# Attention and routing stage of a two-layer kernel: small operands moved to PSUM, four engines' orders replaced

**Profiler page.** How to read it: one execution, slowest core, us unless ns; L and a number is a source line. 1 busy time by engine, 2 the same in 40 slices (tenths; PEclk the granted TensorE clock), 3 DMA queues, 4 the chain that set the end, 5 groups by cost and what they waited for, 6 DMA issues and landing times. The chain is left out here.

```text
span 2340.5 us, 26290 instructions
## 1 busy us (share of the span) xinstructions
PE 1751.4 (75%) x6264; PEld 963.2 (41%) x6264; DVE 1526.8 (65%) x1984; ACT 1158.2 (49%) x1467; POOL 1511.5 (65%) x978
## 2 busy tenths in 40 slices
PE   7956766518992473488888889879879878878888
PEld 7845544306871131134334334343343343333344
DVE  4657788721111558867978867877867877778720
ACT  1444422204431664267577567568468567555322
POOL 1235887770005298879789779779779777877710
PEclk9979887758995785599999999999999989989989
DMA  2500100114451266746566566566557565666400
GB/s 70 200 1 10 44 29 32 53 38 173 158 177 49 91 202 212 239 168 225 190 203 221 194 205 215 170 219 214 186 188 224 182 215 188 205 214 233 181 14 9
DMA packets 119088, 353.42 MB, mean 151 GB/s; under 512 B 17057, under 2 KB 33881, under 8 KB 118688
## 3 DMA queue, kind: packets, MB, share of 16 engines
q1 hardware_dynamic: 110752, 336.02, 42.5%
q0 software_dynamic: 8192, 15.89, 2.2%
HBM read 309.63 MB, written 43.12 MB: 151 GB/s over the span
## 5 line engine op out<-in xcount | busy, mean ns | idle before, releaser
L1580 POOL TENSOR_TENSOR m_h<-m_h,m_Cs 128x1024 f32<-128x1024 f32 x256 | 606.1, 2373 | 184.4 <-POOLq L1579 163.3
L1355 DVE TENSOR_TENSOR_SCAN m_h<-m_dA,ps 128x1024 f32<-128x1024 f32 x256 | 585.2, 2286 | 101.8 <-DVEq L1352 81.0
L1640 PE MATMUL ps<-m_h,const 128*128 128x512 f32 x512 | 270.3, 659 | 101.7 <-PEq L1638 101.7
L1343 DVE TENSOR_TENSOR ps<-m_Bs,ps 128x1024 f32<-128x1024 f32 x256 | 313.6, 1225 | 47.3 <-DVEq L1339 40.1
L1192 ACT ACTIVATE m_dA<-m_delta,m_rate 128x1024 f32<-128x1024 f32 x256 | 282.0, 1141 | 57.0 <-ACTq L1189 53.5
L1586 POOL TENSOR_TENSOR m_h<-m_h 128x1024 f32<-128x1024 f32 x128 | 302.6, 2364 | 10.0
L1537 POOL DMA_INDIRECT m_got<-slot_outs,m_slots x128 | 123.9, 968 | 230.4 <-POOLq L1535 189.8
L1720 PE MATMUL ps<-m_hb,wmf 128*128 128x512 f32 x448 | 224.5, 654 | 44.9 <-PEq L1627 40.8
L1720 PE MATMUL ps<-m_ha,wmf 128*128 128x512 f32 x448 | 199.3, 595 | 12.3 <-PEq L1627 9.4
L1640 PEld LDWEIGHTS ps<-m_h,const 128*128 128x128 f32 x512 | 103.9, 210 | 251.0 <-issue 250.9
L1203 ACT ACT_TABLE_LOAD x96 | 123.2, 1283 | 159.6 <-ACTq L1202 158.7
(11 more groups left out here) (237 smaller groups left out, 2926.5 us busy)
## 6 DMA issues: line engine op xcount, KB each, us to landing
m_Bs<-bc_rows SPq DMA_DIRECT2D x256, 512.0 KB, 4.9
m_Cs<-bc_rows SPq DMA_DIRECT2D x256, 512.0 KB, 4.1
slot_rows<-a_zeros SPq DMA_DIRECT2D x20, 512.0 KB, 7.5
e_xe<-slot_rows SPq DMA_DIRECT2D x16, 640.0 KB, 3.8
slot_outs<-e_ye SPq DMA_DIRECT2D x32, 320.0 KB, 2.2
a_x<-x_dram SPq DMA_DIRECT2D x8, 512.0 KB, 4.8
x_res<-X SPq DMA_DIRECT2D x8, 512.0 KB, 2.7
e_we<-moe_dram SPq DMA_DIRECT2D x16, 256.0 KB, 2.7
```

The lines of the kernel that those rows point to most:

```text
L1343: product = nc.vector.tensor_tensor(dBx, Bs[u % RB][:], dxp, ALU.mult)
L1355: nc.vector.tensor_tensor_scan(h[u % 4][:], dA[u % RA][:], dBx, 0.0, ALU.mult, ALU.add)._wait_ge(v_product, 1).then_inc(v_scan, 1)
L1580: product = nc.gpsimd.tensor_tensor(h[u % 4][:], h[u % 4][:], Cs[u % RB][:], ALU.mult)
L1640: mm = nc.tensor.matmul(acc[:, col[c]], ident, h[u % 4][:, col[c]], start=False, stop=n == NS - 1)
```

**Starting point.**

| | before |
|---|---|
| time, median of 3 runs | 2334.15 us (2333.06 to 2339.89) |
| profiled execution, its own time | 2342.34 us |
| its span | 2340.5 us |
| TensorE (PE) busy | 1751.4 us (75%) |
| VectorE (DVE) busy | 1526.8 us (65%) |
| ScalarE (ACT) busy | 1158.2 us (49%) |
| GpSimd (POOL) busy | 1511.5 us (65%) |

**Computes.**

```python
ln1 = _layernorm(hidden_states, ln1_weight, ln1_bias)
qkv = jnp.einsum('sbh,oh->sbo', ln1, qkv_weight)
...
scores = jnp.einsum('qbhd,kbhd->bhqk', q, k) * scale          # 16 heads of 8
scores = jnp.where(causal, scores, jnp.asarray(-1e+30, dtype))
attn = jax.nn.softmax(scores, axis=-1)
attn_out = jnp.einsum('bhqk,kbhd->qbhd', attn, v).reshape(S_, B_, H_)
proj_out = jnp.einsum('sbh,oh->sbo', attn_out, proj_weight)
hidden_after_attn = hidden_states + proj_out
ln2 = _layernorm(hidden_after_attn, ln2_weight, ln2_bias).reshape(-1, H_)
probs = jax.nn.softmax(ln2 @ router_weight.T, axis=-1)
top_p, top_i = jax.lax.top_k(probs, TOP_K)
...
pos = (jnp.cumsum(onehot, axis=0) * onehot).sum(-1) - 1
keep = pos < cap
buf = buf.at[exp_idx, pos_c].add(ln2[tok] * keep[:, None].astype(dtype))   # rows scattered to the experts
```

**Change tried.** The scores' maximum (smax), the sum of the router's exponentials and its inverse (lsum) and the two largest shares (pk) lie in PSUM instead of SBUF. The small PSUM tiles are spread anew over two banks, so that the logits, the places and the largest shares share one, and the scratch tile "largest" no longer lies over "placed". The router's matmuls (RT) of a group wait until RB of the group before is done, where they waited for its LM. All four lists and the bank pairs are replaced; in them GpSimd makes 9 of the 36 score products instead of 15 and VectorE 27 instead of 21 (0.0, 1.0, 4.1, 7.0, 7.1 and 7.2 go over, 3.2 and 3.3 are swapped), and two copies of queries for GpSimd (QE.1, QE.7) are gone from ScalarE. The lists of TensorE and ScalarE and the bank pairs are left out here.

```diff
             z1, zT1, zTa, zT2 = pb("z1", [P, GT, D]), pb("zT1", [P, GN]), pb("zTa", [P, GN]), pb("zT2", [P, GN])
             Q, qk, qd, av = pb("Q", [P, GN], 2), pb("qk", [P, GN], RQ), pb("qd", [P, GN], 2), pb("av", [P, GN], RV)
             score, attn = pb("score", [P, SEQ, GT * HEADS]), pb("attn", [P, SEQ, GT * HEADS], 2)
-            smax, ssum = pb("smax", [P, GT * HEADS]), pb("ssum", [P, GT * HEADS])
+            ssum = pb("ssum", [P, GT * HEADS])
             att, H = pb("att", [P, GT, D]), pb("H", [P, GT, D])
             mv = pb("mv", [P, GT, 2], 2)
             ve, rs, nm = pb("ve", [P, GT], 2), pb("rs", [P, GT], 2), pb("nm", [P, GT], 2)
-            lg, lmax, lsum, first_of = pb("lg", [P, GT, EXP]), pb("lmax", [P, GT]), pb("lsum", [P, GT]), pb("first_of", [P, GT])
+            lg, lmax, first_of = pb("lg", [P, GT, EXP]), pb("lmax", [P, GT]), pb("first_of", [P, GT])
...
-            rowf, pk, from_row = pb("rowf", [P, 2, TILES]), pb("pk", [P, 2, TILES]), sb("b_from_row", [P, TILES, 2], U32, ph)
+            rowf, from_row = pb("rowf", [P, 2, TILES]), sb("b_from_row", [P, TILES, 2], U32, ph)
...
-            VECTOR_C = ("X.0 X.1 X.2 X.3 S.0.0 SM.0 SB.0 SS.0 X.4 AT.0 X.5 D.1.1 S.1.0 SM.1 HA.0 SB.1 XF.0 SS.1 D.2.0 AT.1 "
-                        "S.2.1 S.2.2 SM.2 X.6 LM.0 SB.2 RA.0 SS.2 RB.0 HA.1 AT.2 XF.1 D.3.2 S.3.0 S.3.1 S.3.3 SM.3 HA.2 SB.3 "
-                        "XF.2 LM.1 SS.3 RA.1 D.4.2 RB.1 D.4.3 AT.3 LM.2 D.4.4 RA.2 X.7 RB.2 S.4.0 S.4.1 SM.4 HA.3 SB.4 XF.3 "
-                        "D.5.0 D.5.1 D.5.2 D.5.3 D.5.4 D.5.5 SS.4 SM.5 SB.5 D.6.3 LM.3 D.6.4 AT.4 RA.3 D.6.5 D.6.6 RB.3 S.6.0 "
-                        "S.6.1 S.6.2 SS.5 SM.6 AT.5 SB.6 HA.4 D.7.3 XF.4 D.7.4 D.7.5 D.7.6 D.7.7 S.7.0 S.7.1 S.7.2 SS.6 SM.7 "
-                        "AT.6 SB.7 LM.4 HA.5 RA.4 XF.5 SS.7 RB.4 HA.6 AT.7 LM.5 XF.6 RA.5 HA.7 RB.5 LM.6 XF.7 RA.6 LM.7 RB.6 "
-                        "RA.7 RB.7").split()
-            GPSIMD_C = ("R1.0 R1.1 R1.2 Q.0.0 R1.3 V.0.0 R1.4 Q.1.0 R2.0 V.1.0 V.1.1 Q.2.1 Q.2.2 R1.5 V.2.0 V.2.1 V.2.2 "
-                        "SC.0.0 Q.3.0 Q.3.1 R2.1 Q.3.3 SC.0.1 SC.0.2 SC.0.3 SC.0.4 R2.2 V.3.0 V.3.1 V.3.2 Q.4.0 Q.4.1 V.3.3 "
-                        "SC.0.5 SC.0.6 SC.0.7 R1.6 SC.1.0 SC.1.1 SC.1.2 SC.1.3 SC.1.4 SC.1.5 SC.1.6 SC.1.7 R1.7 SC.2.0 R2.3 "
-                        "SC.2.1 V.4.0 V.4.1 V.4.2 SC.2.2 V.4.3 Q.6.0 Q.6.1 Q.6.2 V.4.4 V.5.0 V.5.1 V.5.2 V.5.3 V.5.4 SC.2.3 "
-                        "V.5.5 SC.2.4 SC.2.5 SC.2.6 SC.2.7 SC.3.0 SC.3.1 SC.3.2 Q.7.0 Q.7.1 Q.7.2 R2.4 V.6.0 V.6.1 V.6.2 "
-                        "SC.3.3 V.6.3 V.6.4 V.6.5 V.6.6 SC.3.4 SC.3.5 SC.3.6 V.7.0 V.7.1 V.7.2 R2.5 V.7.3 V.7.4 V.7.5 V.7.6 "
-                        "V.7.7 SC.3.7 SC.4.0 SC.4.1 R2.6 SC.4.2 SC.4.3 SC.4.4 SC.4.5 SC.4.6 SC.4.7 R2.7 SC.5.0 SC.5.1 SC.5.2 "
-                        "SC.5.3 SC.5.4 SC.5.5 SC.5.6 SC.5.7 SC.6.0 SC.6.1 SC.6.2 SC.6.3 SC.6.4 SC.6.5 SC.6.6 SC.6.7 SC.7.0 "
-                        "SC.7.1 SC.7.2 SC.7.3 SC.7.4 SC.7.5 SC.7.6 SC.7.7").split()
...
+            VECTOR_C = ("X.0 X.1 X.2 D.0.0 X.3 SM.0 SB.0 D.1.0 SS.0 X.4 D.1.1 SM.1 AT.0 SB.1 D.2.0 X.5 S.2.1 HA.0 S.2.2 SM.2 "
+                        "XF.0 SB.2 SS.1 AT.1 X.6 S.3.0 S.3.1 SS.2 S.3.2 HA.1 D.3.3 SM.3 XF.1 AT.2 LM.0 SB.3 SS.3 RA.0 X.7 "
+                        "S.4.0 RB.0 AT.3 HA.2 LM.1 XF.2 RA.1 HA.3 RB.1 XF.3 D.4.1 LM.2 D.4.2 RA.2 D.4.3 D.4.4 SM.4 RB.2 SB.4 "
+                        "D.5.0 LM.3 D.5.1 RA.3 SS.4 RB.3 AT.4 D.5.2 D.5.3 D.5.4 HA.4 D.5.5 SM.5 XF.4 SB.5 S.6.0 S.6.1 S.6.2 "
+                        "SS.5 D.6.3 D.6.4 D.6.5 D.6.6 SM.6 LM.4 SB.6 RA.4 D.7.0 RB.4 AT.5 D.7.1 SS.6 D.7.2 D.7.3 HA.5 AT.6 "
+                        "XF.5 D.7.4 D.7.5 D.7.6 HA.6 D.7.7 SM.7 XF.6 LM.5 SB.7 SS.7 RA.5 RB.5 LM.6 AT.7 RA.6 HA.7 RB.6 XF.7 "
+                        "LM.7 RA.7 RB.7").split()
+            GPSIMD_C = ("R1.0 R1.1 R1.2 R1.3 V.0.0 R1.4 Q.2.1 V.1.0 V.1.1 Q.2.2 R2.0 R1.5 Q.3.0 Q.3.1 Q.3.2 V.2.0 V.2.1 V.2.2 "
+                        "R2.1 V.3.0 V.3.1 V.3.2 R1.6 Q.4.0 V.3.3 SC.0.0 SC.0.1 SC.0.2 R2.2 SC.0.3 SC.0.4 SC.0.5 SC.0.6 R2.3 "
+                        "SC.0.7 SC.1.0 SC.1.1 SC.1.2 SC.1.3 R1.7 SC.1.4 SC.1.5 SC.1.6 SC.1.7 SC.2.0 V.4.0 V.4.1 V.4.2 V.4.3 "
+                        "V.4.4 SC.2.1 SC.2.2 SC.2.3 SC.2.4 SC.2.5 SC.2.6 SC.2.7 Q.6.0 Q.6.1 Q.6.2 R2.4 V.5.0 V.5.1 V.5.2 "
+                        "SC.3.0 SC.3.1 SC.3.2 SC.3.3 SC.3.4 V.5.3 V.5.4 V.5.5 V.6.0 V.6.1 V.6.2 V.6.3 V.6.4 V.6.5 V.6.6 "
+                        "SC.3.5 SC.3.6 SC.3.7 SC.4.0 R2.5 SC.4.1 SC.4.2 SC.4.3 SC.4.4 SC.4.5 R2.6 SC.4.6 SC.4.7 V.7.0 V.7.1 "
+                        "V.7.2 V.7.3 V.7.4 V.7.5 V.7.6 V.7.7 SC.5.0 SC.5.1 SC.5.2 SC.5.3 SC.5.4 SC.5.5 SC.5.6 R2.7 SC.5.7 "
+                        "SC.6.0 SC.6.1 SC.6.2 SC.6.3 SC.6.4 SC.6.5 SC.6.6 SC.6.7 SC.7.0 SC.7.1 SC.7.2 SC.7.3 SC.7.4 SC.7.5 "
+                        "SC.7.6 SC.7.7").split()
...
-            logits, shares_bank = PS[1][:, 2 * BANK:2 * BANK + P], PS[1][:, 3 * BANK:4 * BANK]
-            placed, hot = shares_bank[:, 0:P], shares_bank[:, P:3 * P].rearrange("p (k t e) -> p k t e", k=2, e=EXP)
-            largest, numbers = placed.rearrange("p (t e) -> p t e", e=EXP), shares_bank[:, 3 * P:3 * P + EXP]
+            small, shares_bank = PS[1][:, 2 * BANK:3 * BANK], PS[1][:, 3 * BANK:4 * BANK]
+            logits, placed, pk = small[:, 0:P], small[:, P:2 * P], small[:, 2 * P:3 * P].rearrange("p (k t) -> p k t", k=2)
+            numbers, lsum = small[:, 3 * P:3 * P + EXP], small[:, 3 * P + EXP:3 * P + EXP + GT]
+            largest, smax = shares_bank[:, 0:P].rearrange("p (t e) -> p t e", e=EXP), shares_bank[:, 3 * P:4 * P]
+            hot = shares_bank[:, P:3 * P].rearrange("p (k t e) -> p k t e", k=2, e=EXP)
             iota = const[:, CONST["iota"]][:, None, :].to_broadcast([P, GT, EXP])
 
             with nc.Block() as block:
@@ -622,7 +625,7 @@
                             else:
                                 last.then_inc(c_S, 1)
                         elif what == "SM":
-                            own(nc.vector.tensor_reduce(smax[:], over_keys(score, s), AX, ALU.max))
+                            own(nc.vector.tensor_reduce(smax, over_keys(score, s), AX, ALU.max))
                         elif what == "SB":
                             if s >= 2:
                                 v.wait_ge(c_V, count(GPSIMD_C, "V", s - 2))
@@ -662,8 +665,8 @@
                             v.sem_inc(c_LM, 1)
                         elif what == "RA":
                             v.wait_ge(c_LE, s + 1)
-                            own(nc.vector.tensor_reduce(lsum[:], lg[:], AX, ALU.add))
-                            own(nc.vector.reciprocal(lsum[:], lsum[:]))
+                            own(nc.vector.tensor_reduce(lsum, lg[:], AX, ALU.add))
+                            own(nc.vector.reciprocal(lsum, lsum))
                             own(nc.vector.tensor_tensor(lg[:], lg[:], per_tile(lsum), ALU.mult))
                             for c in range(2):
                                 top = pk[:, c, s * GT:(s + 1) * GT]
@@ -696,7 +699,7 @@
                             v.sem_inc(c_RB, 1)
 
                     own(nc.vector.tensor_scalar(keep, rowf[:], PAST, None, ALU.is_lt))
-                    own(nc.vector.tensor_tensor(gates.rearrange("p t k -> p k t"), pk[:], keep, ALU.mult))
+                    own(nc.vector.tensor_tensor(gates.rearrange("p t k -> p k t"), pk, keep, ALU.mult))
                     own(nc.vector.tensor_tensor(rowf[:], rowf[:], keep, ALU.mult))
                     own(nc.vector.tensor_copy(from_row[:].rearrange("p t k -> p k t"), rowf[:]))
                     v.sem_inc(c_last, 1)
@@ -739,7 +742,8 @@
                         elif what == "RT":
                             pe.wait_ge(c_ZT2, s + 1)
                             if s:
-                                pe.wait_ge(c_LM, s)
+                                pe.wait_ge(c_RB, s)
                             project(logits, zT2, w["router"], EXP, c_RT)
                         elif what == "PL":
```

More of the change, by code:

```diff
@@ L383, in program @@
             c_free = [sem(f"c_free{c}") for c in range(3)]
-            TENSOR_C = ("T1.0 PK.0 PQ.0 T1.1 PV.0 T1.2 PK.1 AV.0.0 PQ.1 TA.0 PJ.0 PV.1 PK.2 PQ.2 T1.3 AV.1.0 AV.1.1 T2.0 TA.1 "
[5 rows of a table removed]
-                        "T2.7 RT.7 PL.6 PL.7").split()
-            SCALAR_C = ("N1.0 ZT1.0 N1.1 KE.0 QE.0 N1.2 ZT1.1 EX.0 VE.0 N1.3 KE.1 QE.1 ZTa.0 ZT1.2 VE.1 EX.1 KE.2 N2.0 QE.2 "
[3 rows of a table removed]
-                        "N2.7 LE.6 ZT2.7 LE.7").split()
-            VECTOR_C = ("X.0 X.1 X.2 X.3 S.0.0 SM.0 SB.0 SS.0 X.4 AT.0 X.5 D.1.1 S.1.0 SM.1 HA.0 SB.1 XF.0 SS.1 D.2.0 AT.1 "
[5 rows of a table removed]
-                        "RA.7 RB.7").split()
-            GPSIMD_C = ("R1.0 R1.1 R1.2 Q.0.0 R1.3 V.0.0 R1.4 Q.1.0 R2.0 V.1.0 V.1.1 Q.2.1 Q.2.2 R1.5 V.2.0 V.2.1 V.2.2 "
[7 rows of a table removed]
-                        "SC.7.1 SC.7.2 SC.7.3 SC.7.4 SC.7.5 SC.7.6 SC.7.7").split()
```

(12 more changed lines are left out.)

**Predicted.** The prediction took GpSimd, up to the stage's last scatter, as the bound, with VectorE second. Gains of 9 + 2 + 5 = 16 us, less 3 for new waits, gave 2321 us, range 2309 to 2333.

**Outcome.** The edit hardly moved the run time (-0.46%).

The changed kernel took 2326.05 us (median of 10 runs, 2323.17 to 2328.99) against 2338.56 us for the kernel before (10 runs, 2333.06 to 2340.39). The ratio is 0.9954, with a 95% interval of 0.9944 to 0.9965: 10.8 us less by the ratio, 12.5 by the medians.

The account below looks back on a forecast made before the run.

Parts of the forecast that it names:

- 13 us less, 2321 us: Whole kernel: 16 us of gains less 3 for new waits, 2321 us; faster given 0.74, the same 0.18, slower 0.08.
- GpSimd sets the end: Stage's end, 234 to 443 us: GpSimd busy 171.51 of 209 us, most of the rest 0.30 us between scatters.
- Six products off GpSimd: GpSimd's score products: four in the full stretch save 9.3 us, two early ones shorten first groups' chains, about 1 us each.
- The first scatters behind more products: GpSimd before 234 us: the new order fills some of 42 idle us, estimated as 5 us gained.
- Holds cost VectorE about 14 us: VectorE operations with two SBUF inputs, held during GpSimd products: PSUM operands return 5.5 us plus some five times 1.7.
- Three us for new waits: Group's logits wait for the previous group's slots, last layer norm's root stands later on GpSimd: 3 us taken off the gain.
- Rival: Late groups: routing chained through five engines, GpSimd idling about 5 us for each of five, 2345 us; slower given 0.08.

**Why the time was right and the reasons were not.**

**The main cause.** The gain comes from the place of three small operands of VectorE, not from the work taken off GpSimd. With the old orders of all engines and only the scores' maximum, the two largest shares and the inverse sum in PSUM the kernel took 2321.34 us, 0.9928 of the kernel before, about 17 us less; the same kernel with these three in SBUF took 2339.16 us, 0.9998. With the new orders and the three in SBUF nothing was left either (2336.93 us, 0.9993). The new orders with their moved products added no measurable gain: the full change, 0.9954 (0.9944 to 0.9965), stands rather behind the old orders with the operands in PSUM (0.9909 to 0.9947). In the profile of the full change GpSimd's waits for VectorE are 20.9 us less than before, but its waits for TensorE and ScalarE rose by 23.0 us, from 21.3 to 44.3.

**How an operand's place became time, in the old orders.** In the kernel before, VectorE's subtraction of the maximum read two tensors of SBUF while GpSimd was multiplying, and was held: it took 6.57 us where it needs 0.95. In the timeline of VectorE and GpSimd of the kernel before (L629 the subtraction, L469 the start of a layer norm's root, L492 the products of shares and values; in brackets the idle time before and its releaser):

```profile
328.88 6.57 DVE L629 TENSOR_TENSOR b_attn<-b_score,b_smax 128x768 f32<-128x768 f32 x1
```

```profile
336.55 9.78 POOL L492 TENSOR_TENSOR b_av<-b_attn,b_V 128x1024 f32<-128x1024 f32 x5 [1.93 <-ACT b_attn L566]
```

The exponentials could start only at 335.63 us, and GpSimd stood still for 1.93 us until it had them. The second hold delayed the residual and the norm behind it, and GpSimd waited 5.35 us for that:

```profile
371.64 6.10 DVE L629 TENSOR_TENSOR b_attn<-b_score,b_smax 128x896 f32<-128x896 f32 x1 [0.34 <-DVEq L575]
```

```profile
382.12 0.24 POOL L469 TENSOR_SCALAR b_nm<-b_mv 128x8 f32<-128x8 f32 x1 [5.35 <-DVEq L586]
```

GpSimd itself caused the hold that it then paid for. With the maximum in PSUM the same subtraction took 0.95 us in the midst of GpSimd's products, and with that one operand alone moved, in the old orders, the kernel was 10.8 us faster (0.9954).

**In the new orders** it went another way. There no subtraction was held, even with the maximum in SBUF. The holds fell on the routing: on the multiply of the shares by the inverse sum (L670) and on the equality test, in which each share is compared with the largest (L674). With the new orders and the three operands in SBUF, the routing of one group and what waited for it (L754 is TensorE's count of the places, L762 its sums of GpSimd's products, L495 such a product):

```profile
434.88 2.88 DVE L670 TENSOR_TENSOR b_lg<-b_lg,b_lsum 128x128 f32<-128x128 f32 x1
```

```profile
438.34 1.62 DVE L674 TENSOR_TENSOR ps<-b_lg,b_pk 128x128 f32<-128x128 f32 x1
442.31 1.88 DVE L674 TENSOR_TENSOR ps<-b_lg,b_pk 128x128 f32<-128x128 f32 x1
```

```profile
446.86 0.79 PE L754 MATMUL ps<-b_marked,const 128*128 128x128 f32 x2 [3.44 <-DVEq L687]
```

```profile
451.66 1.96 POOL L495 TENSOR_TENSOR b_av<-b_attn,b_V 128x1024 f32<-128x1024 f32 x1 [5.66 <-PE ps L762]
```

The count waited 3.44 us for VectorE, the next sums stand behind it in TensorE's list, and GpSimd's last product of shares and values waited 5.66 us for those. In the full change the same multiply took 0.29 us (at 431.72), the equality tests 0.29 and 0.30, and the last product followed the one before it without a wait: it ended at 445.54 us instead of 453.62.

The Trainium skill, "SBUF — State Buffer", section "Who interferes with whom", says that a VectorE instruction with two SBUF inputs contends with a GpSimd instruction that reads SBUF, and one with at most one does not, outside certain modes. This case agrees: 6.57 and 0.95 us for one subtraction beside GpSimd's products. It also names copies and casts among those that can contend, under conditions; the traces agree, as copies of 0.18 us took 1.56 and casts of 0.18 up to 2.01.

**Point by point.**

- *13 us less, 2321 us.* Measured: 10.8 us less by the ratio, 2326 us, inside the range of 2309 to 2333.
- *GpSimd sets the end; what it does not use is mostly the 0.30 us between scatters.* Failed in what was drawn from it. From 234 to 443 us GpSimd was idle for 37.5 us; 19.6 of them stood before scatters without a releaser, mostly 0.30 us at a time, but 9.6 were waits for VectorE, and with the three operands in PSUM, in the old orders, none of these was left. In the whole stage 38.1 of its 98.6 idle us were of the first kind and 35.0 were waits for VectorE, which fell to 22.9. An engine 82% busy over a stretch was read as full, when the waits in it could be listed by releaser.
- *Six products off GpSimd are 9 + 2 us off the path.* Failed as the main term. The whole change took 16.3 us of busy time off GpSimd, but its idle time rose by 4.4 and the stage fell by 11.9. In the old orders with the operands in PSUM, four moved products took 8.7 us off GpSimd and the stage grew by 1.2, as GpSimd's waits for VectorE rose from 22.9 to 31.0. Only inside the new orders did they count: put back there, the stage grew by 4.5 us and the time by about 7.
- *The first scatters behind more products fill 5 us of idle time.* Failed as a gain. Before 234 us GpSimd was indeed busy longer, 41.90 us instead of 37.87. But the first scatter moved from 233.94 to 257.02 us, the idle time ahead of it rose from 41.9 to 47.6 us, and over the whole stage GpSimd was idle 4.4 us longer.
- *Holds cost VectorE about 14 us, off the path.* The mechanism was right; size and place were not. The row given for "no hold" with an operand in PSUM, a product of 1.22 us at 382.23, could not show it, as GpSimd was between two runs of products (376.77 to 384.87); the 0.95 us of the old orders beside a running product do. The subtraction, the shares' multiply and the equality test gave back 23.6 us (10.6, 4.8 and 8.2), where 14 were counted: a second long subtraction and the equality test had been left out. The 10.6 us are not PSUM's alone, as the new orders gave them back with the maximum in SBUF too. And 6.9 us of new holds appeared in a scan, a copy and a cast that still go from SBUF to SBUF. VectorE's busy time in the stage fell by 9.0 us although it took on six products.
- *Three us for new waits, of the router's matmuls for the slots of the group before and of the last layer norm's root.* Size and place were wrong: what GpSimd waited anew were the 23.0 us for TensorE and ScalarE.
- *Rival: the longer wait of the router's matmuls chains the late groups and costs 5 us each.* It did not. In the old orders that wait, with the operands in SBUF, came to 0.9998. In the changed kernel VectorE waited 12.4 us for logits, 9.8 of them once: there TensorE was waiting for the last norm, whose root began at 464.18 us, and the slots of the group before were ready before it (466.16 against 466.96). GpSimd's scatters went on meanwhile, with one gap of 1.81 us.

The forecast sum came near by luck: an over-large term for the moved products stood in for the term of the holds, which had been set aside as slack.

**What to carry to other kernels.**

When VectorE and GpSimd both stream from SBUF, look in the timeline for instructions of one shape with two durations (0.29 and 2.00 us, 0.95 and 6.57): a hold showed here as busy time, not as a wait. Moving one small, often read operand to PSUM removed it here. Before calling an engine full, list its waits by releaser: 35 of GpSimd's 98.6 idle us were waits for VectorE, and shortening VectorE paid more than taking work off GpSimd. Follow such a wait through a third engine as well: in the new orders VectorE's holds reached GpSimd as waits for TensorE. When a change mixes operand placement with a new order, run the placement alone in the old order: here it came out about 5 us under the full change by the medians.

**What the runs showed of the hardware.**

A hold can outlast the instruction that causes it. GpSimd's products around the first long hold, in the kernel before:

```profile
325.75 6.96 POOL L485 TENSOR_TENSOR b_qk<-b_Q,wmf 128x1024 f32<-128x1024 f32 x3
332.67 1.96 POOL L492 TENSOR_TENSOR b_av<-b_attn,b_V 128x1024 f32<-128x1024 f32 x1
```

The subtraction issued at 328.88 us did not finish when the running product of 2.3 us did, but at 335.45, after GpSimd's run of back-to-back products had ended at 334.63; the one at 371.64 ended at 377.74, the run of products at 376.77. Small operations were let in between two products, as this equality test of VectorE against four products of GpSimd:

```profile
419.47 1.64 DVE L671 TENSOR_TENSOR ps<-b_lg,b_pk 128x128 f32<-128x128 f32 x1
```

```profile
418.99 7.93 POOL L492 TENSOR_TENSOR b_av<-b_attn,b_V 128x1024 f32<-128x1024 f32 x4
```

It ended at 421.11 us, the products at 426.92. Why one waits for the end of the run and another does not stays open; no run here varied it.
